# Running a block's two matrix products as whole phases instead of interleaving them chunk by tile

**Profiler page.** One profiled execution on the slowest core, in us unless ns is written; L12 is line 12 of the kernel. 1 busy time (PEld: TensorE's weight loads), 2 busy tenths in 40 slices (PEclk: granted clock), 3 DMA queues, 4 the chain that ended last, 5 costly groups with the idle time before them and its releaser, 6 DMA issues.

```text
span 213.9 us, 3701 instructions
## 1 busy us (share of the span) xinstructions
PE 207.6 (97%) x1321; PEld 184.9 (86%) x1321; DVE 172.0 (80%) x370; ACT 132.8 (62%) x233; POOL 117.4 (55%) x96
## 2 busy tenths in 40 slices
PE   7999999899999999999999999999999999999994
PEld 3678889699989989998999999998999999999993
DVE  6699998699979796999978897878878787555755
ACT  4369659745749477694878476584947577444600
POOL 2456384958365626939594636646564655325320
PEclk9999999999999999999999999999999999999999
DMA  6998820000000000000000000020202010020205
GB/s 200 360 404 270 274 103 0 2 3 0 0 3 0 2 2 0 0 0 0 3 0 0 0 3 2 2 101 0 98 0 98 0 69 29 5 93 0 98 3 196
DMA packets 5201, 12.96 MB, mean 61 GB/s; under 512 B 706, under 2 KB 1090, under 8 KB 5188
## 3 DMA queue, kind: packets, MB, share of 16 engines
q1 hardware_dynamic: 5042, 12.72, 16.3%
q10 hardware_dynamic: 146, 0.07, 0.2%
HBM read 8.60 MB, written 4.19 MB: 60 GB/s over the span
## 4 chain that ended last, share of the span: by engine, by line
PE 90%; DVE 4%; POOL 3%; DMA 1%; ACT 1%; issue 0%; DVEq 0%
PE ps_o L795 40%; PE ps_h L777 40%; PE ps_n L760 6%; PE ps_o L740 2%; DMA brow<-ada_rows 1%; POOL norm L275 1%; PE ps_h L734 1%; POOL rstd L259 1%; PE ps_n L795 1%; PE ps_h L740 1%; POOL gated L269 1%; DVE n_lo L540 1%; DVE xhat L574 0%; DVE norm L584 0%; DVE norm L640 0%
## 5 line engine op out<-in xcount | busy, mean ns | idle before, releaser
L439 ACT ACTIVATE ps_h<-ps_h,cond 128x512 f32<-128x512 f32 x64 | 42.1, 657 | 59.9 <-PE ps_h L777 59.6
L795 PE MATMUL ps_o<-w_hi,g_hi 128*128 128x256 f32 x252 | 72.2, 286 | 0.0
L795 PE MATMUL ps_o<-w_hi,g_lo 128*128 128x256 f32 x252 | 71.3, 283 | 0.0
L795 PE MATMUL ps_o<-w_lo,g_hi 128*128 128x256 f32 x252 | 71.3, 283 | 0.0
L269 POOL TENSOR_TENSOR gated<-gated,gateb 128x512 f32<-128x512 f32 x30 | 40.7, 1357 | 46.2 <-DVE gated L552 46.0
L545 DVE TENSOR_TENSOR g_lo<-ps_h,g_hi 128x512 fp32r<-128x512 f32 x64 | 43.9, 687 | 23.7 <-ACT g_hi L442 23.4
L777 PE MATMUL ps_h<-n_hi,w_lo 128*128 128x512 f32 x128 | 50.7, 396 | 0.0
L777 PE MATMUL ps_h<-n_hi,w_hi 128*128 128x512 f32 x128 | 50.5, 394 | 0.0
L795 PEld LDWEIGHTS ps_o<-w_hi,g_hi 128*128 128x128 f32 x252 | 48.1, 191 | 1.9
L795 PEld LDWEIGHTS ps_o<-w_lo,g_hi 128*128 128x128 f32 x252 | 48.1, 191 | 1.8
L795 PEld LDWEIGHTS ps_o<-w_hi,g_lo 128*128 128x128 f32 x252 | 48.1, 191 | 0.0
(11 more groups left out here) (72 smaller groups left out, 187.7 us busy)
## 6 DMA issues: line engine op xcount, KB each, us to landing
X<-x SPq DMA_DIRECT2D x7, 512.0 KB, 4.4
y<-X SPq DMA_DIRECT2D x7, 512.0 KB, 2.6
w<-ssm_bwd_w SPq DMA_DIRECT2D x4, 256.0 KB, 5.5
w<-ff_w SPq DMA_DIRECT2D x4, 256.0 KB, 6.1
adaw<-ada_w SPq DMA_DIRECT2D x3, 256.0 KB, 4.6
X<-x SPq DMA_DIRECT2D x2, 256.0 KB, 3.2
adaw<-ffada_w SPq DMA_DIRECT2D x1, 512.0 KB, 5.7
b2s<-b SPq DMA_DIRECT2D x1, 384.0 KB, 8.1
```

The costliest lines, as they stand in the source:

```text
L439: nc.scalar.activation(ps_h[:, c, :], ps_h[:, c, :], func, bias=b1s[:, f * HC + c:f * HC + c + 1]).then_inc(s_gelu, 1)
L795: ins = nc.tensor.matmul(dst, g[:, c, t * P:(t + 1) * P], w[:, c, :], start=(c == 0 and n == 0), stop=(c == HC - 1 and n == 2))
```

**Timings so far.**

| what | before |
|---|---|
| time, median of 3 runs (lowest to highest) | 215.51 us (215.43 to 217.16) |
| the profiled execution: its own time, and its span in the trace | 215.71 us, 213.9 us |
| TensorE matmuls busy | 207.6 us (97% of the span), granted clock 1.00 |
| VectorE / ScalarE / GpSimd busy | 172.0 / 132.8 / 117.4 us |
| TensorE busy from 22 to 34 us | 12.00 of 12 us |
| TensorE busy from 34 to 46 us | 11.05 of 12 us |
| TensorE busy in each 12 us stretch from 46 to 202 us | 12.00 of 12 us |
| chain that ended last | TensorE 90%, VectorE 4%, GpSimd 3% |
| mean of one activation (L439) and one `g_hi` write (L442), 128x512 | 657 ns and 598 ns |

**Computes.**

```python
emb = silu(cond) @ ada_w + ada_b
shift, scale, gate_msa = split(emb, 3, axis=1)
norm = layernorm(x) * (1.0 + scale[:, None]) + shift[:, None]
norm = where(m, norm, 0.0)
fwd = gelu(norm @ ssm_w1 + ssm_b1, approximate=False) @ ssm_w2 + ssm_b2
bwd = flip(gelu(flip(norm) @ bwd_w1 + bwd_b1, approximate=False) @ bwd_w2 + bwd_b2)
x = x + gate_msa[:, None] * where(m, fwd + bwd, 0.0)
ff_ada = silu(cond) @ ffada_w + ffada_b
shift_mlp, scale_mlp, gate_mlp = split(ff_ada, 3, axis=1)
ff_norm = layernorm(x) * (1.0 + scale_mlp[:, None]) + shift_mlp[:, None]
h = gelu(ff_norm @ ff_w1 + ff_b1, approximate=True)
out = x + gate_mlp[:, None] * (h @ ff_w2 + ff_b2)
```

**Patch.** In a step TensorE now does all four chunks of block i, then the transposes of block i+1, then all four tiles of block i-1. ScalarE does the four activations in a row, then the copies of the transposed block, then the normalisation. VectorE does the four `g_lo`, with the residual between the second and the third, and then `n_lo`, a gate half, the row scaling and the other gate half. At the start, the transposes of block 2 stand between the second and third tile of block 0; GpSimd adds the shift of block 3 before the power, the product and a bias addition; VectorE scales the rows of block 3 ahead of the second gate half of block 0. The last step has the same form without transposes. No operation is added or dropped.

```diff
--- before.py
+++ after.py
@@ -340,10 +340,10 @@
                                         ALU.mult).then_inc(s_gateb, 1)
             pool.wait_ge(s_gateb, 2)
             add_bias(0, 0, 0)
+            add_shift(3, 0)
             reciprocal_std(4, 0)
             neg_mean_rstd(4, 0)
             add_bias(0, 0, 1)
-            add_shift(3, 0)
 
             add_bias(1, 0, 0)
             add_shift(4, 0)
@@ -443,8 +443,8 @@
 
             def step(i, q, f, fnext, last=False, tail=False, split=None):
 
-                gelu(i, q, f, 0)
-                gelu(i, q, f, 1)
+                for c in range(HC):
+                    gelu(i, q, f, c)
                 if not last:
                     n_high(i + 1, 1 - q)
                 if split:
@@ -453,8 +453,6 @@
                 if not tail:
                     act.wait_ge(s_scaled, i - 1)
                     normalise(i + 2, q, fnext)
-                gelu(i, q, f, 2)
-                gelu(i, q, f, 3)
 
             normalise_tail0()
             split_first(w1_hi[0], w1[0], s_w1l[0], 0)
@@ -481,11 +479,11 @@
 
             gelu(2, 0, 0, 0)
             gelu(2, 0, 0, 1)
+            gelu(2, 0, 0, 2)
+            gelu(2, 0, 0, 3)
+            n_high(3, 1)
             act.wait_ge(s_scaled, 1)
             normalise(4, 0, 0)
-            gelu(2, 0, 0, 2)
-            n_high(3, 1)
-            gelu(2, 0, 0, 3)
             with act.Fori(1, PAIRS - 1) as k:
                 step(2 * k + 1, 1, 0, 0)
                 step(2 * k + 2, 0, 0, 0)
@@ -596,18 +594,17 @@
                 if not tail:
                     tile_stats(i + 2, fnext, q)
                     dve.wait_ge(s_stat, i + 3)
+                    variance(i + 2, q)
                 g_low(i, q, 0)
-                if not tail:
-                    variance(i + 2, q)
+                g_low(i, q, 1)
                 residual(i - 2, fprev[0])
-                g_low(i, q, 1)
+                g_low(i, q, 2)
+                g_low(i, q, 3)
                 if not last:
                     n_low(i + 1, 1 - q)
                 gate_half(i - 1, fprev[1], 0)
                 if not tail:
                     scale_rows(i + 2, fnext)
-                g_low(i, q, 2)
-                g_low(i, q, 3)
                 gate_half(i - 1, fprev[1], 1)
 
             nc.vector.memset(warm[:], 0.0).then_inc(s_warm, 1)
@@ -673,27 +670,27 @@
             g_low(1, 1, 0)
             variance(3, 1)
             g_low(1, 1, 1)
+            g_low(1, 1, 2)
             dve.wait_ge(s_gate, 1)
             gate_half(0, 0, 0, first=True)
-            g_low(1, 1, 2)
-            tile_stats(4, 0, 0)
             g_low(1, 1, 3)
             n_low(2, 0)
+            tile_stats(4, 0, 0)
+            scale_rows(3, 0)
             gate_half(0, 0, 1)
             dve.wait_ge(s_stat, 5)
             variance(4, 0)
-            scale_rows(3, 0)
             dve.wait_ge(s_mask, 1)
             dve.wait_ge(s_rows1, 1)
 
             g_low(2, 0, 0)
+            g_low(2, 0, 1)
+            g_low(2, 0, 2)
             residual(0, 0)
-            g_low(2, 0, 1)
+            g_low(2, 0, 3)
+            n_low(3, 1)
             gate_half(1, 0, 0)
             scale_rows(4, 0)
-            g_low(2, 0, 2)
-            n_low(3, 1)
-            g_low(2, 0, 3)
             gate_half(1, 0, 1)
             with dve.Fori(1, PAIRS - 1) as k:
                 step(2 * k + 1, 1, (0, 0), 0)
@@ -797,16 +794,15 @@
                 if t % 2 == 1 or (last and t == 2):
                     ins.then_inc(s_o, 1)
 
-            def step(i, q, f, fprev, behind=1, last=False):
-
-
-                tiles_after = ((0,), (1,), (), (2, 3)) if last else ((0,), (1,), (2,), (3,))
+            def step(i, q, f, fprev, behind=0, first=False):
+
+
                 for c in range(HC):
                     first_product(i, q, f, c)
-                    if c == behind and not last:
+                for t in range(NT):
+                    if t == behind:
                         transposes(i + 1)
-                    for t in tiles_after[c]:
-                        second_product(i - 1, 1 - q, fprev, t, first=(behind == HC - 1))
+                    second_product(i - 1, 1 - q, fprev, t, first=first)
 
 
             pe.wait_ge(s_warm, 1)
@@ -838,8 +834,8 @@
             transposes(1, early=True)
             embed(ps_o[:, 2, :], 0, 2, s_adag[0])
             embed(ps_o[:, 3, :], 1, 2, s_adag[1]).then_inc(s_emb, 1)
-            step(1, 1, 0, 0, behind=3)
-            step(2, 0, 0, 0, behind=2)
+            step(1, 1, 0, 0, behind=2, first=True)
+            step(2, 0, 0, 0)
             with pe.Fori(1, PAIRS) as k:
                 step(2 * k + 1, 1, 0, 0)
                 step(2 * k + 2, 0, 0, 0)
@@ -850,7 +846,10 @@
             with pe.Fori(0, PAIRS) as k:
                 step(2 * k + (NB + 1), 1, 1, 1)
                 step(2 * k + (NB + 2), 0, 1, 1)
-            step(ALL - 1, 1, 1, 1, last=True)
+            for c in range(HC):
+                first_product(ALL - 1, 1, 1, c)
+            for t in range(NT):
+                second_product(ALL - 2, 0, 1, t)
             for t in range(NT):
                 second_product(ALL - 1, 1, 1, t, last=True)
```

**Predicted.** The prediction took TensorE, busy 207.6 of 213.9 us, to bound the kernel. It summed 215.5 - 1.2 (stall) - 0.9 (switching) = 213.4, and allowing for a partly kept stall said 213.5 us, 8 in 10 between 212.7 and 215.2.

**Effect.** Run time went down by 1.0%.

The changed kernel takes 213.17 us (median of 14 runs, 212.76 to 214.64) against 215.50 us before (14 runs, 214.90 to 217.16). The ratio is 0.9897 with a 95% interval of 0.9881 to 0.9913. The profiled execution took 213.13 us, with a span of 211.3 us (before 213.9).

A forecast was written before the change was run, and what follows sets the result against it.

The forecast's parts named there:

- The stall: Block 2: block 3's transposes wait for GpSimd's shift, which ends at 42.4 us; the new order gives back about 1.2 us.
- The switching: TensorE's changes between its two products: three of four vanish per block, 0.06 us, about 0.9 us over 15 blocks.
- The consumers: ScalarE follows chunks every 1.36 us; next block split by 8.6 us, wanted 12.1; normalised block 14.3, wanted 17.6.
- The feared way to a slower end: Longer VectorE queue before row scaling delays the normalised block; 11 steady blocks stall 0.3 us each, giving about 217.
- 0.1 us of hedge: Allowance for a partly kept stall in block 2, taking the forecast from 213.4 to 213.5 us.

**Why the prediction was right, and where its reasons were too short.**

The prediction was 213.5 us with a range of 212.7 to 215.2; the kernel took 213.17, ratio 0.9897 (0.9881 to 0.9913). So the forecast of a gain near 1% held, though two steps of its reasoning did not: what TensorE asks for once the stall is gone, and when in a step the transposes come.

**The main cause.** The kernel became faster because one stall of TensorE in the start was removed and because TensorE changes less often between its two products. TensorE is the chain that ended last from block 1 to the last product, so both gains reach the end undiminished. With the start alone changed the ratio was 0.9941 (0.9913 to 0.9968), with the steady and last steps alone 0.9958 (0.9927 to 0.9990), and the product of the two, 0.9899, agrees with the measured whole. In us of 215.5 that is about 1.3 for the start and 0.9 for the rest, each to about 0.6 us.

**The stall: its size was right, its reason incomplete.** The prediction put 1.2 us on the transposes of block 3, which waited for GpSimd's shift of the norm. Blocks 1 and 2 lost 1.39 us in the trace (25.59 to 24.20); two steps' share of the switching is 2 x 0.06 = 0.12, which leaves 1.27. About 0.1 of that was another wait, for the low part of block 2 in the first chunk of block 2 (1.49 us to the next tile instead of 1.39). The shift was laid out to end at 38.4 with the transposes due at 40.0; it ended at 37.9 and they were due at 39.3, a margin of 1.4 us instead of 1.6. What the prediction left out is what TensorE asks for next. With only GpSimd's shift moved ahead, the kernel before took 215.71 us against 215.42 (ratio 1.0005, 0.9972 to 1.0037). The transposes stopped waiting, and TensorE then waited in the first chunk of block 3 for that block's low part, and for the last low part of block 2's hidden layer behind it. VectorE finished the latter at 48.85 us, against 48.55 in the kernel before. There TensorE wanted it only at 48.99, because it had been stalled; without the stall it wanted it at 47.7. So of the 1.2 us hardly anything could be gained while VectorE's queue stayed as it was.

The changed start moves that queue too. TensorE's four chunks of block 1 stand in a row, and VectorE has the low parts of block 2 done at 32.9 us instead of 35.3 (0.4 us of that is the earlier start of block 1). It scales the rows of block 3 from 34.2 instead of 36.4, and GpSimd, given both early, has shift and bias addition done by 40.6. TensorE transposes block 3 at 39.3, and VectorE splits it ahead of a gate half and a row scaling: the low part is done at 44.1, before TensorE begins block 3 at 45.95. Which of these moves are needed was not tried piece by piece. What was shown is that GpSimd's order alone gives nothing, that the whole start alone gives the full 1.3 us, and that the changed kernel with GpSimd's order put back loses 2.4 us in blocks 1 and 2 (26.63 instead of 24.20).

**The switching: right in sign and size.** From the last step of the kernel before, where two chunks happened to stand together, the prediction read that a chunk behind a chunk takes 1.36 us and behind a tile 1.39, that tiles in a row cost 0.01 more, and so 0.06 us a step and 0.9 us over 15 blocks. Measured: a step of 12.10 us instead of 12.16; 0.71 us over 12 steps, 0.04 in the last and 0.12 in blocks 1 and 2, 0.87 in all. With chunks and tiles in pairs, which leaves two such neighbours of each kind in a step instead of three, a step took 12.12 us. In block 1 of the changed kernel the transposes stand between the tiles, and that step lasts 12.10 us too (21.75 to 33.85). So the gain goes with the neighbours, and neither with the place of the transposes nor with a product being whole. What makes a chunk behind a tile slower stays open. Its six matmuls start 0.23 to 0.24 us apart instead of 0.22 to 0.23, all along the chunk and not just the first, and no wait is shown before any of them.

**The consumers kept up,** as predicted, with a margin that was smaller in some steps. The prediction had the next block's low part ready near 8.6 us into a step; in the step that began at 45.95 it was done 8.8 us in. It had the normalised block after that ready near 14.3 and wanted near 17.6, a margin of 3.3 us. In eight of the twelve steps from block 3's on the transposes began 2.9 us after the shift had ended; in the step that began at 45.95 the shift had ended at 60.62, 14.7 us in, and they began at 63.52. In the other four the margin was 1.4 to 2.6 us. The smallest, 1.4, is the shift that ended at 110.51 with the transposes at 111.94; it stands in the stretch where GpSimd also splits the second weights and a residual addition took 3.72 us.

**The feared way to a slower end had a wrong step.** It said that the transposes come 1.4 us earlier after their step's start, and would then stall 0.3 us in each steady block. In steady steps they come 1.3 us later: 5.47 us after the start of the step (45.95 to 51.42) where it was 4.21 before (47.77 to 51.98). That gives the normalised block more time, and from 22 us on TensorE waited for nothing in the trace of the changed kernel. A sum of 213.4, without the 0.1 us of hedge, would have been nearer.

**The traces overstate the difference by the start.** The spans differ by 2.6 us, the medians by 2.3. The first product of block 1 began at 22.18 us in the trace of before and at 21.75 in that of after, and at 21.91 to 22.27 in the five other kernels, 22.00 and 22.07 with the old start and 21.91 to 22.27 with the changed one. So these 0.4 us move between executions. The other stretches differ by 2.1 us together.

**What to carry to other kernels.**

When one engine bounds the kernel with no waits left, look at the intervals between starts of its instructions, by what stood before them; the trace of before may hold the changed order somewhere (here in the last step) and so give its price. When a stall is put down to the last operation before it, look at what the stalled engine asks for next, and how long that had been ready: here the next input was ready only 0.4 us before it was wanted, so a stall of 1.2 us could not be gained back by moving one operation ahead. An operation that is moved ahead can also shorten or lengthen another that it ran beside. Measure parts of a change both alone and taken away: GpSimd's shift ahead of its other operations was worth nothing added to the kernel before and 2.4 us taken from the kernel after.

**What the runs showed of the hardware.**

A small VectorE operation can last until a GpSimd one that is under way ends. In the changed kernel (timeline of VectorE, then of GpSimd, twice):

```profile
36.31 1.59 DVE L525 TENSOR_SCALAR negm<-mv 128x4 f32<-128x4 f32 x1
```

```profile
35.47 2.41 POOL L275 TENSOR_TENSOR norm<-norm,rows 128x1024 f32<-128x1024 f32 x1 [2.05 <-DVE norm L531]
```

```profile
50.67 1.66 DVE L562 SCALAR_TENSOR_TENSOR X<-gated,maskf,X 128x256 f32<-128x256 f32 x4
...
99.15 3.72 DVE L562 SCALAR_TENSOR_TENSOR X<-gated,maskf,X 128x256 f32<-128x256 f32 x4
```

```profile
99.08 2.72 POOL L281 TENSOR_TENSOR w_lo<-w,w_hi 128x512 fp32r<-128x512 f32 x2
```

The `negm` operation has a median of 0.17 us and took 1.59 here; it ended at 37.90, when GpSimd's shift (35.47 to 37.88) ended. The residual addition took 1.66 us at 50.67, and 3.72 at 99.15 beside two GpSimd subtractions of on-chip tensors; in the kernel before it took 3.78 us beside the shift. The Trainium skill, "SBUF — State Buffer", section "Who interferes with whom", says that VectorE's second pair of ports is GpSimd's too, and that in VectorE's two-port modes, which `tensor_scalar` can enter, the one that comes second is blocked for the whole instruction of the other. The end of `negm` at the end of the shift agrees with that; in which mode `negm` ran, no run shows. In the kernel with TensorE in pairs one such long residual addition (3.71 us) stood ahead of a wait of TensorE of about 0.7 us; in the changed kernel TensorE did not wait.

The changed kernel with the shift put back behind the other operations, whose transposes waited 2.2 us for GpSimd, showed a mean granted clock of 0.992 in seven of its ten executions, and those took 216.87 to 218.94 us against 215.46 to 216.09 of the rest; the changed kernel and the other four stayed at 0.997 or above (1.000 is the upper level, 2.4 GHz). No profile of such an execution was taken, so where in it the clock fell, and whether the wait was the reason, stays open.
